# First self-attention batch of a decoder layer: another order of VectorE's preparations and of the first energies

## The edit

VectorE's four rotations of batch 0 now follow one another; the gate rows are split behind them instead of ahead of them. The low part of the fourth weight (Wo), which was made between two rotations, and `split_t` move into the first iteration. There the mask of group 1 stands directly behind `split_t`, ahead of the statistics of batch 1, and the weight split stands between these statistics and the normalisation. On TensorE the energies of group 0 of batch 0 are issued ahead of the projection of the gate's inner rows (`project_t`) and its wait for the gate weights. Nothing else is changed.

```diff
-            def iteration(b, u, gated=None, last=False, between={}):
+            def iteration(b, u, gated=None, first=False, last=False, between={}):
                 mask_energies(0, b)
+                if first:
+                    split_t(b)
+                    mask_energies(1, b)
                 if not last:
                     statistics(b + 1)
                     mean_and_variance(b + 1)
+                if first:
+                    split_weight(3)
                 if gated is not None:
                     gate_output(0, b - 1, u, gated)
-                mask_energies(1, b)
+                if not first:
+                    mask_energies(1, b)
                 if not last:
                     normalise(b + 1)
...
             clip_angles()
-            split_gate_rows()
             dve.wait_ge(table_sin, 1)
             dve.wait_ge(const_made, CONSTS)
-            rotate(0, 0, u)
-            rotate(1, 0, u)
-            rotate(2, 0, u)
-            split_weight(3)
-            rotate(3, 0, u)
-            split_t(0)
-            iteration(0, uses(1))
+            for g in range(NG):
+                rotate(g, 0, u)
+            split_gate_rows()
+            iteration(0, uses(1), first=True)
...
-            iteration(B - 1, uses(3), uses(2, B - 2), True)
+            iteration(B - 1, uses(3), uses(2, B - 2), last=True)
...
             def iteration(b, u, earlier, first=False, last=False):
-                energies(0, b)
                 if not first:
+                    energies(0, b)
                     project_o(0, b - 1, u)
...
             project_v(1, 0, u)
+            energies(0, 0)
             pe.wait_ge(g_split, 3)
             project_t(0, u)
             iteration(0, uses(1), uses(0), first=True)
```

## The program it belongs to

```python
q, k, v = silu(x @ Wq), silu(x @ Wk), x @ Wv          # x: layernormed, 16 heads of 32
q, k = [concat(t * cos(theta * pos), t * sin(theta * pos)) for t in (q, k)]
energy = einsum('bhnd,bhmd->bhnm', q, k) * tril(ones)
out = einsum('bhnm,bhmd->bhnd', energy, v) @ Wo
out = layernorm(out * sigmoid(x @ G1 @ G2)) * gamma + beta
```

## The kernel as it stood

| what | value |
|---|---|
| time, median of 3 runs | 1182.48 us (1180.56 to 1184.12) |
| profiled execution | 1180.21 us, span 1178.6 us |
| busy PE / DVE / ACT / POOL | 96% / 67% / 47% / 52% |
| TensorE's granted clock, 0 to 29 us | 1.00 |
| the same, 29 to 36 us | 0.78 |
| the same, 36 to 44 us | 0.98 |
| the same, 44 to 52 us | 1.00 |
| sine table, ScalarE | starts at 26.51 us, takes 1.70 us |
| first V projection, 12 matmuls | 23.81 to 26.58 us |
| second V projection, 12 matmuls | 31.54 to 35.80 us |
| aggregation of batch 1's statistics, VectorE | 0.25 us |
| first mask / second mask, VectorE | start at 38.44 / 41.62 us |

### Profiler output for the unedited kernel

The page is one execution under the profiler, slowest core; times in us unless marked ns, Lnnn a source line. Parts: engine busy times, 40 slices in busy tenths (PEclk is TensorE's granted clock), DMA queues, the critical chain, the costliest instruction groups (busy, mean ns, idle before and its releaser), DMA issues.

```text
span 1178.6 us, 23833 instructions
## 1 busy us (share of the span) xinstructions
PE 1131.5 (96%) x9037; PEld 880.6 (75%) x9053; DVE 788.1 (67%) x1442; ACT 558.4 (47%) x936; POOL 612.9 (52%) x488
## 2 busy tenths in 40 slices
PE   8899999999889999999999999999999998899996
PEld 7788888887768888888888888888888865444443
DVE  7667567776566666566666666666665564788885
ACT  4344434443345445445445444445445444476673
POOL 6011147764345666676666665676676552334330
PEclk9999999999999999999999999999999997999999
DMA  6545728745543245254344344344344775154442
GB/s 201 161 154 178 229 72 267 243 141 155 149 125 99 51 114 149 55 122 130 76 111 119 82 128 104 84 125 116 72 124 109 149 164 94 48 137 111 122 116 71
DMA packets 126785, 149.05 MB, mean 126 GB/s; under 512 B 71536, under 2 KB 83956, under 8 KB 126659
## 3 DMA queue, kind: packets, MB, share of 16 engines
q1 hardware_dynamic: 114691, 125.26, 41.3%
q0 software_dynamic: 11984, 22.39, 5.9%
q10 hardware_dynamic: 8, 0.00, 0.0%
HBM read 68.96 MB, written 17.51 MB: 73 GB/s over the span
## 4 chain that ended last, share of the span: by engine, by line
PE 78%; DVE 8%; issue 4%; ACT 4%; DMA 2%; POOL 2%; SPq 2%; ACTq 0%; DVEq 0%; POOLq 0%
PE xa_psR L2140 29%; PE sa_psR L61 14%; PE xa_psM L2173 8%; PE xa_psO L2197 8%; PE xa_psS L2154 7%; PE sa_psE L840 3%; DVE xa_k_space L1242 2%; PE xa_psR L2097 2%; DVE sa_et L575 1%; PE sa_psO L857 1%; DMA cv<-in_ctx_dram 1%; POOL sa_g L380 1%; PE xa_psM L1365 1%; PE xa_psO L2207 1%; PE xa_psO L1387 1%
## 5 line engine op out<-in xcount | busy, mean ns | idle before, releaser
L1985 DVE TENSOR_REDUCE xa_m_part<-xa_psM 112x1 f32<-112x376 f32 x512 | 266.1, 544 | 216.9 <-PE xa_psM L2173 214.0
L1774 POOL TENSOR_TENSOR xa_sum_space<-xa_sum_space,space 125x896 f32<-125x896 f32 x116 | 247.1, 2130 | 102.6 <-ACT space L1903 98.1
L1903 ACT ACTIVATE space<-xa_psS 125x448 f32<-125x448 f32 x384 | 208.2, 544 | 181.5 <-PE xa_psS L2154 179.8
L2173 PE MATMUL xa_psM<-xa_k,xa_q 104*112 104x376 f32 x512 | 161.5, 354 | 10.3 <-DVE xa_m_part L1985 6.8
L2154 PE MATMUL xa_psS<-xa_q,xa_k 104*125 104x224 f32 x768 | 146.3, 273 | 1.4 <-ACT space L1903 1.3
L2154 PEld LDWEIGHTS xa_psS<-xa_q,xa_k 104*125 104x125 f32 x768 | 138.7, 189 | 5.6 <-ACT space L1903 2.2
L2173 PEld LDWEIGHTS xa_psM<-xa_k,xa_q 104*112 104x112 f32 x512 | 87.7, 177 | 32.7 <-issue 13.6
L2197 PE MATMUL xa_psO<-space,cv 125*32 125x224 f32 x1536 | 95.6, 363 | 0.9 <-ACT space L1903 0.9
L2140 PE MATMUL xa_psR<-xa_cT_hi,w_lo 128*128 128x376 f32 x256 | 91.6, 358 | 0.0
L2140 PE MATMUL xa_psR<-xa_cT_hi,w_hi 128*128 128x376 f32 x256 | 86.4, 337 | 0.1
L2140 PE MATMUL xa_psR<-xa_cT_lo,w_hi 128*128 128x376 f32 x256 | 86.5, 338 | 0.0
(11 more groups left out here) (210 smaller groups left out, 2588.8 us busy)
## 6 DMA issues: line engine op xcount, KB each, us to landing
xa_k<-xa_k_st SPq DMA_DIRECT2D x378, 94.0 KB, 2.2
xa_q<-xa_q_st SPq DMA_DIRECT2D x192, 56.0 KB, 2.3
cv<-in_L_ffn_w_gate_dram SPq DMA_DIRECT2D x16, 512.0 KB, 5.0
cv<-in_L_ffn_w_up_dram SPq DMA_DIRECT2D x16, 512.0 KB, 4.4
cv<-in_L_ffn_w_down_dram SPq DMA_DIRECT2D x16, 512.0 KB, 4.8
cv<-in_ctx_dram POOLq DMA_DIRECT2D x7, 1000.0 KB, 12.7
w_tern<-sa_tern SPq DMA_DIRECT2D x24, 256.0 KB, 3.4
sa_x_raw<-in_x_dram SPq DMA_DIRECT2D x8, 448.0 KB, 6.2
```

The source lines that it names most:

```text
L1774: nc.gpsimd.tensor_tensor(p_sum[:], before, tile, ALU.add).then_inc(p_summed, 1)
L1903: nc.scalar.activation(pT[:, (s + i) % 2, j], psS[0:KB, (HG * i + j) % EXP_BANKS, 0:2 * N], ACT.Exp).then_inc(exp_done, 1)
L1985: V.tensor_reduce(m_part[:, t, jj, seg:seg + 1], psM[0:T, seg, 0:SEG], AX.X, ALU.max).then_inc(mx_read, 1)
L2173: M.matmul(psM[0:T, seg, 0:SEG], q4[0:ROWS, g, jj, t * T:(t + 1) * T], k4[0:ROWS, g % 2, jj, seg * SEG:(seg + 1) * SEG], start=True, stop= ...
```

## Forecast, written ahead of the run

TensorE, busy without pause from group 3's energies at 46.50 us, sets the end. Of 4 us gained 3.5 return, leaving 0.5; a likely low-clock spell costs 1 to 1.7, net +0.3: 1182.6 us, range 1180.0 to 1185.2.

## Measured

The edit hardly moved the run time (+0.35%).

| | before | after |
|---|---|---|
| median | 1177.87 us (22 runs) | 1182.55 us (22 runs) |
| lowest to highest | 1173.55 to 1184.41 us | 1178.73 to 1187.40 us |
| ratio after / before | | 1.0035, 95% interval 1.0022 to 1.0047 |

By the ratio the change makes the kernel about 4.1 us slower (0.35% of 1178 us); the two medians lie 4.7 us apart. The three runs of before that stood ahead of the prediction (median 1182.48) lay above its usual time. The profiled execution of after took 1187.40 us, span 1185.8 us.

What follows compares the result with a forecast made beforehand.

Steps and rivals of the forecast that it cites:

- the rotations start sooner: VectorE, directly behind the sine table's end at 28.2 us: without the GpSimd wait and gate rows, rotations start about 1.25 us sooner.
- TensorE's wait of 2.12 us shrinks to 0.85: TensorE's wait, following the second ScalarE Silu buffer and the last V projection, shrinks from 2.12 us to about 0.85.
- the second mask comes some 4 us sooner: First batch: first energies near 33.1 us, first mask near 34.6, second near 37.7, some 4 us sooner than before.
- a spell of 1.2 GHz at 29 to 36 us that would probably go: Lower-clock spell at the V projections, the second taking 1.5 us longer than the first; it probably goes.
- VectorE has 5.1 us in a row ahead of the third mask: Behind the second mask: statistics 1.28, aggregation 0.25, split 2.28, normalisation 1.32 us; third mask near 44.3 us, before 44.80.
- 3.5 of the 4 us are given back: Third mask: of 4 us gained, 3.5 are given back; the fourth energies start about 0.5 us sooner.
- TensorE is idle for 2.9 us: TensorE has no work from about 41.4 us until the normalised rows at 44.3, idle for 2.9 us.
- a spell of lower clock of 1 to 1.7 us behind it: After TensorE's idle time, a low-clock spell like that inside the projections costs 1 to 1.7 us; likelier than not.
- the net: Whole kernel: gain at the fourth energies against the likely low-clock spell, near zero, +0.3 us.
- The way it named for a slower end: Clock falls in both places, masks slip, split keeps VectorE until 45.7 us; with the low spell, end at about 1185.5 us.

## Afterwards

### Why the prediction was right in its number and wrong in its step

The main cause: the change put VectorE's work for batch 1 and the weight split in one chain between the second and the third mask. That stretch, start to start, grew from 3.18 to 7.75 us. Of the growth of 4.57 us the split is 2.26, statistics and aggregation, now behind both masks, 1.58, and a wait for GpSimd's reciprocal root 1.01; a wait of 0.37 for TensorE went. Meanwhile TensorE ran out of work for 4.05 us and did the fourth energies at 1.2 GHz. Measured from the sine table to the first projection of batch 1, the stage takes 23.20 and 24.01 us in two traces of the changed kernel, and 21.00 and 19.42 in two of the kernel before. Against the trace of before without a spell of 1.2 GHz (19.42) it is:

| term | us |
|---|---|
| second mask sooner (11.84 to 9.51) | -2.33 |
| second to third mask (3.18 to 7.75) | +4.57 |
| third mask to fourth energies (1.70 to 1.82) | +0.12 |
| fourth energies to projection, at 1.2 GHz (2.70 to 4.12) | +1.42 |
| sum | +3.78 |

The second trace of the changed kernel gives +4.59 in the same way; against the trace of before with the spell (21.00) the two are 2.20 and 3.01 us longer. The time measured is 4.1 us. The difference then stands still: from 60 to 320 us VectorE's instructions are about 5.2 us later than in that trace, of which 1.41 us lie ahead of the end of the sine table, where the program is the same. Further on single executions of either kernel drift apart (these two to 14.6 us, the two of the kernel before from 2.4 to 7.4 us), which the change does not explain. With the split taken out of the chain and TensorE kept busy by a few matmuls nobody reads, the ratio was 0.9994 (0.9978 to 1.0009) instead of 1.0035 (1.0022 to 1.0047): together these two make up the loss.

Point by point:

- Forecast: the rotations start sooner, TensorE's wait of 2.12 us shrinks to 0.85, and the second mask comes some 4 us sooner. The mechanism was right (the wait is 0.96 and 1.02 us in two kernels of the changed order in which TensorE came on time), and against the trace that it was read from so was the size (3.90 us). But 1.5 of these 4 us were counted for a spell of 1.2 GHz at 29 to 36 us that would probably go. That figure itself set the end of one V projection against the start of another; taken alike, from the first matmul's start to the next product's start, the two differ by 1.3 us (4.06 against 2.77). A second trace of the kernel before, with the same wait (2.13 us), has no such spell. Against that one the masks are 1.7 to 2.3 us sooner. A cost that one execution happened to have was booked as a gain of the change.
- Forecast: VectorE has 5.1 us in a row ahead of the third mask, so 3.5 of the 4 us are given back. The right step, mis-sized by 1.1 us: it took 6.2 us. The sum added up VectorE's own work and put its wait for GpSimd's reciprocal root at nothing. In the kernel before, VectorE did the second mask in that time; behind both masks it has none left to do. The wait is 1.01 us in the changed kernel, where GpSimd's small addition took 2.08 us beside the weight split, and 1.33 to 1.34 us where the addition took 0.23. The Trainium skill, "SBUF — State Buffer", section "Who interferes with whom", says that a VectorE instruction with two SBUF inputs contends with a GpSimd instruction that reads SBUF, that the ports which they share are an exclusive lock, and that the order of issue decides who blocks. The trace agrees: the split reads two SBUF tiles and began first (41.40 against 41.67 us), and the addition ended just behind it. But with the normalisation put ahead of the split the addition took 0.23 us and the third mask came no sooner, at a ratio of 1.0039 (1.0020 to 1.0059). So the slow addition alone is not the cost; the chain is.
- The masks in a row cost something without the split, too. In the kernel before, statistics and normalisation stood beside TensorE's energies of groups 1 and 2 and were hidden. Behind both masks they are not. With only the split moved away, second to third mask is still 5.89 us against 3.18, which eats the 2.06 us that this kernel gains at the second mask.
- Forecast: TensorE is idle for 2.9 us, and a spell of lower clock of 1 to 1.7 us behind it is likelier than not. Right in place and in the size of the spell (1.4 to 1.6 us), but taken at about half weight; the idle time was 4.05 us, partly as the normalised rows waited for the root as well. The spell came in both traces of the changed kernel, in that with the split moved away and in that with the normalisation first. With matmuls in the wait it did not, and the ratio was 1.0024 (1.0007 to 1.0040).
- The number. 1182.6 us was forecast and 1182.55 measured, which is luck: the base of 1182.48 was 4.6 us above the 1177.87 us that the kernel before takes over 22 runs, and a loss of about that size was not forecast (the net was called +0.3 us, and the number adds only 0.1). So the forecast of no change missed a loss of 0.35%, and the chance of 0.05 for slower by over 0.3% was too small. The way it named for a slower end had the right parts, the late mask by the split and the low spell. It wanted the clock to fall in both places; one was enough.

### What to carry to other kernels

Work that waits behind nothing is not free to stand anywhere: put it beside the other engine's work, and a piece with slack (the weight split, first wanted a whole batch later) where its engine is idle. Before a wait or a slow spell is counted as a gain, see whether a second trace of the same kernel has it. When work is added up as a chain, add what each step waits for on other engines, too. When a reordering opens a wait of some microseconds on TensorE, price what follows at 1.2 GHz as well.

### What the runs showed of the hardware

- A GpSimd addition on 112 x 2 elements took 2.08 us beside VectorE's two-input subtraction of 128 x 2048 (2.26 us), in three traces of three where both met, and 0.23 us in the five traces where they did not meet.
- Waits of 2.20 and 0.56 us in TensorE were followed by 1.2 GHz in one kernel, and waits of 2.12 to 2.13 us in one of two traces of another. The Trainium skill, "TensorE: Matmul & The Clock Gate", section "What's actually happening", calls the number of slow matmuls at the start of one kernel variable from run to run. No run here looks at that number; further on in the kernel the two traces of the kernel before do differ (clock 0.78 and 1.00 at 29 to 36 us).
- With the same program up to there, TensorE's wait near 17 us for the low part of a weight was 1.43 us in four traces, and the clock stayed at 1.00; it was 1.53 to 2.46 us in the other four, and the clock at 15 to 20 us was 0.68 to 0.76. That is no rule: behind the wait of 2.13 us ahead of 30.75 us it stayed at 1.00.
- At 1.2 GHz the energies (32 rows deep, 32 matmuls) took 2.59 to 2.60 us against 1.42, the transposes 1.76 against 0.98 to 0.99.
